# Expert tiles: first weights loaded alone into eight buffers, norm vectors and first bias read from a table on chip by expert number

## Chip, cores and metric

The kernel runs on one core of one Trainium2 chip. The metric is device time in microseconds (us). Engines are called TensorE (PE in the rows, its weight loads PEld), VectorE (DVE), ScalarE (ACT), GpSimd (POOL) and SyncE (SP); SP here only issues transfers.

## What is computed

Three layers on `x` of shape (4, 32, 32, 128), that is 4 sequences of 1024 tokens with 128 channels, all in float32:

```
layer 0   mLSTM block: up = x W_up', causal conv of width 4, q/k/v in blocks of 4, gates,
          decayed causal attention over 1024 tokens, 8 heads of 32, head norm, gate, W_down
layer 1a  attention over the 4 sequences (causal, softmax of tanh(x fc_w + fc_b) . score_w)
layer 1b  mixture of experts, 8 experts, 2 for each token:
          h = norm(row) * ln_g[e] + ln_b[e]
          y = gelu(h W1[e] + b1[e]) W2[e] + b2[e]          (128 -> 512 -> 128)
          out = row + sum over the token's two experts of weight * y
```

## The kernel before, in words

The tokens go through in eight blocks of 128 places (T = 8), the four sequences side by side. Each block runs layer 0 (exponents, scores, values of eight heads), then, one to four blocks later, the attention over the sequences and the router. POOL scatters each block's rows, twice each, into `expert_rows` in memory, sorted by expert (`scatter`).

Then come 72 expert tiles of 128 rows, nine rounds of eight, named (round, place) or by number, so that tile 25 is (3,1). The list of tiles is made in three parts, when four, six and eight blocks are scattered; tiles 0 to 39 (rounds 0 to 4) are written out and interleaved by hand with the last blocks' work, round 5 is written out too, and the rest are loops. Each engine runs its own list in order:

- SP loads a tile's rows (`rows`, `load_rows`, line 403) and its weights (`weights`, `load_weights`, line 407). Each needs a number from the tile table: the first row (`row_of`, line 397) or the expert (`expert_of`, line 400), loaded into a register. A row load waits until the tile eight places earlier has been sent (`y_sent`, eight row buffers). A weight load waits for the gelu of the tile four places earlier (`gelu_done`, four buffers of `w1p`). In the loop `feed` issues the weights of tile i and the rows of tile i+2.
- TensorE turns the rows (`turn_in`, line 1238), makes the first product (`hidden`, line 1250) and the second (`result`, line 1264). Its order is: turn of i+2, first product of i, result of i-1.
- VectorE scales and shifts the turned rows (`inputs`, line 2002), adds the second bias (`y_sum`, line 2011) and weighs (`y_scale`, line 2021). ScalarE does gelu (line 785), in four pieces.
- POOL sends the result to `expert_out` (`send`, line 2475). At the end SP waits for all sends, loads `expert_out`, VectorE sums and ScalarE's queue stores.

The weights travel packed: `expert_pack`, made in memory at the start, holds for each expert W1 (512 columns), the four columns of b1 and the two norm vectors, 518 columns in all; `inputs` and gelu read the vectors from the tile's own weight buffer:

```
w = w1p[:, u % WBUFS, :]
v.tensor_scalar(xeT[:, u % WBUFS, :], pS[u % 2][:, 0:ROWS], w[:, F + FK:F + FK + 1],
                w[:, F + FK + 1:F + FK + 2], ALU.mult, ALU.add)
```

The second weights `w2` and bias `b2b` of all experts lie on chip and are already addressed by an expert number: a round's eight numbers are packed into one word of three bits each (`doneby`), loaded once a round (`early`, `round_`) and taken apart with shifts.

In the blocks, VectorE's list (`step`) holds among others `weigh` (scores times decay), `norm_a` and `norm_b` (head norm), `softmax_in` (of the attention over sequences), whose exponential on ScalarE stands ahead of the attention's rows (line 698), which TensorE turns (line 1138). `tail_rows` on SP stores nine blocks of empty rows behind the experts' rows before the last part of the list.

Of the kernel before, what the change touches and what calls it, by code (L numbers as in the profile page):

```python
# [27 lines left out]
P = 128  # L28
B = 4
C = 128  # L30
# [28 lines left out]
PACK = F + FK + 2  # L59
# [45 lines left out]
def block_kernel(nc, a, out):  # L105
    ctx = ExitStack()
    with ctx:
# [16 lines left out]
        pack = nc.dram_tensor("expert_pack", [E, P, PACK], F32).ap()  # L124
# [38 lines left out]
        w1p = sb("w1p", [P, WBUFS, PACK])  # L163
# [102 lines left out]
        tex = sb("tex", [1, 1 + MOE_TILES])  # L266
# [4 lines left out]
        doneby = sb("doneby", [1, ROUNDS], I32)  # L271
        power = sb("power", [1, UNROLL])
# [89 lines left out]
        def _(sp):  # L362
# [22 lines left out]
            sp.dma_start(pack[:, :, 0:F], a["L1_ffn_W1"]).then_inc(sem("packed"), 16)  # L385
# [4 lines left out]

            with nc.allow_non_contiguous_dma(reason="small weights, once"):
                taken(sp, None, "lnT")
                taken(sp, None, "b1")
                sp.dma_start(pack[:, :, F:].rearrange("e p c -> p e c"), small[:, :, :]).then_inc(sem("packed"), 16)
# [20 lines left out]
            def weights(r, u):  # L415
                i = UNROLL * r + u
                after(sp, "gelu_done", i - WBUFS + 1)
                load_weights(expert_of(i), u)

            def list_known(k):  # L420
                if k == 0:
                    sp.wait_ge(sem("packed"), 16 * 2)
                sp.wait_ge(sem("list_made"), 2 * (k + 1))
# [19 lines left out]
            def feed(r, u, more):  # L443
                i, v = UNROLL * r + u, (u + 2) % UNROLL
                more = more or u < UNROLL - 2
                e = expert_of(i)
                row = row_of(i + 2) if more else None
                sp.wait_ge(sem("gelu_done"), i - WBUFS + 1)
                load_weights(e, u)
                if more:  # L450
                    sp.wait_ge(sem(f"y_sent{v}"), 16 * SUBS * (r + (0 if u < 6 else 1)))
                    load_rows(row, v)

            list_known(0)
            rows_landed(0)
# [6 lines left out]
            rows(0, 4)  # L462
            rows(0, 5)
            weights(0, 2)
            rows(0, 6)
            weights(0, 3)
            rows(0, 7)
            weights(0, 4)
            weights(0, 5)
            weights(0, 6)  # L470
# [8 lines left out]
            weights(1, 3)  # L479
            rows(1, 4)  # L480
            rows(1, 5)
            weights(1, 4)
            rows(1, 6)
            weights(1, 5)
            weights(1, 6)
            weights(1, 7)
            weights(2, 0)
            rows(1, 7)
            rows(2, 0)
            rows(2, 1)  # L490
            weights(2, 1)
            weights(2, 2)
            rows(2, 2)
            rows(2, 3)
            list_known(1)
            weights(2, 3)
            weights(2, 4)
            weights(2, 5)
            rows(2, 4)
            rows(2, 5)  # L500
            rows(2, 6)
            weights(2, 6)
            weights(2, 7)
            rows(2, 7)
            rows_landed(1)
            rows(3, 0)
            rows(3, 1)
            weights(3, 0)
            weights(3, 1)
            weights(3, 2)  # L510
            rows(3, 2)
            weights(3, 3)
            rows(3, 3)
            rows(3, 4)
            weights(3, 4)
            weights(3, 5)
            rows(3, 5)
# [6 lines left out]
            weights(4, 0)  # L524
            rows(4, 2)
            weights(4, 1)
            rows(4, 3)
            weights(4, 2)
            list_known(2)
            rows(4, 4)  # L530
            weights(4, 3)
            tail_rows()
            weights(4, 4)
            weights(4, 5)
            rows(4, 5)
            rows_landed(2)
            rows(4, 6)
            weights(4, 6)
            rows(4, 7)
            rows(5, 0)  # L540
            weights(4, 7)
            rows(5, 1)
            rows(5, 2)
            rows(5, 3)
            rows(5, 4)
            weights(5, 0)
            weights(5, 1)
            weights(5, 2)
            rows(5, 5)
            weights(5, 3)  # L550
            for u in range(WBUFS, UNROLL):
                feed(EARLY_ROUNDS, u, True)
            with sp.Fori(EARLY_ROUNDS + 1, ROUNDS - 1) as r:
# [14 lines left out]
        def _(act):  # L568
# [194 lines left out]
            def inputs(r, u):  # L763
                i = UNROLL * r + u
                act.wait_ge(sem("rows_turned"), i + 1)
                act.wait_ge(sem(f"weights_loaded{u}"), 16 * (r + 1))
                w = w1p[:, u % WBUFS, :]
                nc.scalar.activation(xeT[:, u % WBUFS, :], pS[u % 2][:, 0:ROWS], ACT.Identity, bias=w[:, F + FK + 1:F + FK + 2],
                                     scale=w[:, F + FK:F + FK + 1]).then_inc(sem("inputs_ready"), 1)
# [9 lines left out]
            def gelu(r, u):  # L779
# [115 lines left out]
            gelu(0, 0)  # L895
            gelu(0, 1)
            gelu(0, 2)
            route_rows(T - 3)
            gelu(0, 3)
            attn_tanh(T - 2)  # L900
            gelu(0, 4)
            rows_turned(T - 3)
            gelu(0, 5)
            attn_exp(T - 2)
            attn_rows(T - 1)
            gelu(0, 6)
            attn_turned(T - 1)
            route_exp(T - 3)
            gelu(0, 7)
            send_rows(T - 3)  # L910
            gelu(1, 0)
            gelu(1, 1)
            gelu(1, 2)
            route_rows(T - 2)
            attn_tanh(T - 1)
            gelu(1, 3)
            rows_turned(T - 2)
            gelu(1, 4)
            gelu(1, 5)
            attn_exp(T - 1)  # L920
            route_exp(T - 2)
            gelu(1, 6)
            gelu(1, 7)
            send_rows(T - 2)
            gelu(2, 0)
            gelu(2, 1)
            route_rows(T - 1)
            gelu(2, 2)
            rows_turned(T - 1)
            gelu(2, 3)  # L930
            route_exp(T - 1)
            gelu(2, 4)
            gelu(2, 5)
            send_rows(T - 1)
            gelu(2, 6)
            gelu(2, 7)
            gelu(3, 0)
            gelu(3, 1)
            gelu(3, 2)
            gelu(3, 3)  # L940
            gelu(3, 4)
            gelu(3, 5)
            gelu(3, 6)
            gelu(3, 7)
            gelu(4, 0)
            gelu(4, 1)
            gelu(4, 2)
            gelu(4, 3)
            gelu(4, 4)
            gelu(4, 5)  # L950
            gelu(4, 6)
            gelu(4, 7)

            with act.Fori(EARLY_ROUNDS, ROUNDS) as r:
                for u in range(UNROLL):
                    gelu(r, u)
# [8 lines left out]
        def _(pe):  # L965
# [275 lines left out]
            def hidden(r, u):  # L1241
# [7 lines left out]
                for k in range(FK):  # L1249
                    last = mm(pA[u % 2][:, ROWS * k:ROWS * k + ROWS], w1p[:, u % WBUFS, P * k:P * k + P],  # L1250
                              xeT[:, u % WBUFS, :], start=True, stop=True)
# [17 lines left out]
            def early(r):  # L1269
                if r == 0:  # L1270
                    pe.wait_ge(sem("w2_loaded"), 16 * E)
                pe.wait_ge(sem("experts_packed"), 1 + (r >= LISTS[1][0] // UNROLL))
                return pe.value_load(doneby[0:1, r:r + 1], min_val=0, max_val=E ** UNROLL - 1)
# [133 lines left out]
            first0 = early(0)  # L1407
# [6 lines left out]
            hidden(0, 1)  # L1414
            result(0, 0, first0 & (E - 1))
# [1187 lines left out]
```

## Time and profile before

| | us |
|---|---|
| median of three runs | 636.83 |
| lowest, highest | 633.12, 644.49 |
| the profiled execution, its own time | 636.76 |
| its span, first to last instruction | 634.9 |
| mean granted TensorE clock in it | 0.911 of full speed |

The span holds three stretches: tables and transposes up to about 45 us, the eight blocks up to about 385 us with the first tiles behind them, and the tiles up to 612 us; the rest is the final sum. Times in rows count from the span's start.

### The profile page before, as it was taken

Reading aid. Unit: us, or ns where it says so; the run is one execution under the profiler, and the core shown is the slowest. Engines: PE = TensorE matmul, PEld = TensorE weight load, DVE = VectorE, ACT = ScalarE, POOL = GpSimd, SP = SyncE. Lnnn points to the kernel's source line nnn. Section 1 sums busy time; section 2 is a strip of 40 time slices with the busy share of each in tenths; the row PEclk is TensorE's granted clock in tenths of the full one; section 3 lists DMA queues with packets and bytes.
Section 4 is the critical chain, followed back from the end, with each engine's and each line's share of the span. In section 5 each row is a group of like instructions: output and inputs, shape, how many; then the busy total and the mean of one; then the engine's idle time right before and its main releaser. Section 6 shows DMA issues by size and latency. Waiting matters only on the chain.

```text
span 634.9 us, 13666 instructions
## 1 busy us (share of the span) xinstructions
PE 506.2 (80%) x4080; PEld 410.2 (65%) x4081; DVE 404.9 (64%) x1332; ACT 335.5 (53%) x871; POOL 254.5 (40%) x272
## 2 busy tenths in 40 slices
PE   6558999989989998898899768777769647888840
PEld 4434867768666775685777647677668546777740
DVE  7433577785967988889888868776663123333326
ACT  4064666585755765757467355675644323444420
POOL 7402004150332315625735382657775332333340
PEclk9578899989989999899899886988989968999985
DMA  7920000000000000000000014335545545455539
GB/s 168 257 44 1 2 0 2 2 1 1 2 2 1 2 1 19 14 6 18 18 18 1 24 45 120 105 106 148 144 135 143 140 115 152 132 147 157 157 98 344
DMA packets 46002, 47.47 MB, mean 75 GB/s; under 512 B 9015, under 2 KB 32457, under 8 KB 45936
## 3 DMA queue, kind: packets, MB, share of 16 engines
q1 hardware_dynamic: 35696, 35.58, 21.5%
q0 software_dynamic: 4352, 8.47, 3.8%
q10 hardware_dynamic: 5888, 2.62, 1.5%
q8 instruction: 33, 0.54, 0.3%
q14 instruction: 33, 0.27, 0.2%
HBM read 35.46 MB, written 13.80 MB: 78 GB/s over the span
## 4 chain that ended last, share of the span: by engine, by line
PE 29%; DVE 17%; issue 16%; DMA 12%; ACT 9%; POOL 8%; SPq 8%; DVEq 1%; POOLq 0%; ACTq 0%
DMA expert_out<-xT 5%; PE pO L1118 4%; DMA w1p<-expert_pack 3%; POOL expert_rows L2452 3%; PE pS L1096 3%; PE pG L1024 2%; DVE cacc L1653 2%; DVE PT L1711 2%; SPq L400 2%; PE pA L1250 2%; PE pG L1040 2%; DMA ktok<-expert_out 2%; SPq L397 2%; PE pG L1059 2%; DMA xT<-expert_rows 2%
## 5 line engine op out<-in xcount | busy, mean ns | idle before, releaser
L785 ACT ACTIVATE xT<-pA,w1p 128x128 f32<-128x128 f32 x288 | 81.7, 368 | 98.1 <-PE pA L1250 98.1
L2475 POOL DMA_INDIRECT expert_out<-xT x72 | 70.4, 977 | 95.3 <-DVE xT L2021 82.9
L1250 PE MATMUL pA<-xT,w1p 128*128 128x128 f32 x576 | 84.1, 292 | 7.5 <-DVE xT L2002 7.4
L1264 PE MATMUL pO<-w,xT 128*128 x576 | 80.4, 285 | 5.3 <-ACT xT L785 5.3
L1250 PEld LDWEIGHTS pA<-xT,w1p 128*128 128x128 f32 x576 | 75.1, 203 | 11.2 <-DVE xT L2002 9.7
L2002 DVE TENSOR_SCALAR xT<-pS,w1p 128x128 f32<-128x128 f32 x72 | 29.3, 408 | 81.6 <-DMA w1p<-expert_pack 69.4
L1264 PEld LDWEIGHTS pO<-w,xT 128*128 128x128 f32 x576 | 73.8, 201 | 6.4 <-issue 6.2
L2452 POOL DMA_INDIRECT expert_rows<-xrow,slot x64 | 64.5, 1007 | 27.9 <-issue 17.1
L1118 PEld LDWEIGHTS pO<-vext,PT 128*128 128x128 f32 x512 | 64.4, 195 | 8.0 <-DVE PT L1711 3.4
L1118 PE MATMUL pO<-vext,PT 128*128 128x64 f32 x512 | 64.2, 274 | 1.9 <-DVE PT L1711 1.9
L1711 DVE TENSOR_TENSOR PT<-pS,D 128x512 f32<-128x512 f32 x64 | 43.3, 685 | 20.3 <-PE pS L1096 18.5
L2445 POOL TENSOR_TENSOR var<-var,mhalf 128x16 f32<-128x16 f32 x16 | 47.2, 2959 | 14.0 <-DVE var L1751 14.0
L2445 POOL TENSOR_TENSOR rs<-rs,mhalf 128x4 f32<-128x4 f32 x16 | 16.3, 1022 | 90.4 <-DVE rs L1836 52.8
L1238 PE MATMUL pS<-ident,xT 128*128 128x128 f32 x72 | 22.4, 313 | 37.3 <-DMA xT<-expert_rows 24.9
L681 ACT ACTIVATE D<-pA 128x512 f32<-128x512 f32 x64 | 38.4, 600 | 22.5 <-PE pA L1087 11.8
L2432 POOL TENSOR_TENSOR vs<-vext,gtok 128x1056 f32<-128x1056 f32 x7 | 13.8, 1965 | 77.1 <-ACT gtok L675 69.2
L1653 DVE SCALAR_TENSOR_TENSOR cacc<-xm,convw,cacc 128x512 f32<-128x512 f32 x48 | 38.5, 801 | 6.7 <-ACT cacc L600 5.1
L1238 PEld LDWEIGHTS pS<-ident,xT 128*128 128x128 f32 x72 | 10.8, 150 | 43.7 <-DMA xT<-expert_rows 31.9
L1096 PEld LDWEIGHTS pS<-qT,xact 32*128 32x128 f32 x512 | 31.8, 190 | 10.9 <-issue 9.3
L1096 PE MATMUL pS<-qT,xact 32*128 32x128 f32 x512 | 38.0, 288 | 0.0
L1024 PE MATMUL pG<-xT,wupT 128*128 128x512 f32 x64 | 34.2, 644 | 2.5 <-DVE x L1774 2.1
L2011 DVE TENSOR_TENSOR xT<-pO,b2b 128x128 f32<-128x128 f32 x72 | 20.9, 290 | 22.8 <-PE pO L1264 20.2
(313 smaller groups left out, 1076.7 us busy)
## 6 DMA issues: line engine op xcount, KB each, us to landing
w1p<-expert_pack SPq DMA_DIRECT2D x72, 259.0 KB, 2.8
xT<-expert_rows SPq DMA_DIRECT2D x72, 65.0 KB, 2.3
x_tok<-in_x SPq DMA_DIRECT2D x8, 256.0 KB, 6.4
expert_pack<-in_L_ffn_W SPq DMA_DIRECT2D x1, 2048.0 KB, 12.0
w<-in_L_ffn_W SPq DMA_DIRECT2D x8, 256.0 KB, 7.9
xT<-expert_out SPq DMA_DIRECT2D x4, 512.0 KB, 5.0
out<-x_tok ACTq DMA_DIRECT2D x8, 256.0 KB, 6.4
expert_out<-xT POOLq DMA_INDIRECT x72
```

The source lines that it names most:

```text
L681: nc.scalar.activation(D[:, h % 2].rearrange("p b i -> p (b i)"), pA[h % 2][:, :], ACT.Exp).then_inc(sem("decay_ready"), 1)
L785: nc.scalar.activation(hidT[u % 2][:, k, :], pA[u % 2][:, ROWS * k:ROWS * k + ROWS], ACT.Gelu, bias=w1p[:, u % WBUFS, F + k:F + k + 1]).th ...
L1024: mm(bank[:, :], wupT[:, of, :], xT[:, :, P * t:P * t + P], start=True, stop=True).then_inc(written, 1)
L1096: last = mm(pS[k][:, P * b:P * b + P], xact2[t % 2][q:q + DH, f, b, :], qT2[t % 2][q:q + DH, f, b, :], start=True, stop=True)
L1118: last = mm(pO[b // 2][:, o:o + OS], PT[:, h % 2, b, :], vext2[t % 2][:, w:w + OS], start=False, stop=(h % HPH == HPH - 1), skip_group_che ...
L1250: last = mm(pA[u % 2][:, ROWS * k:ROWS * k + ROWS], w1p[:, u % WBUFS, P * k:P * k + P], xeT[:, u % WBUFS, :], start=True, stop=True)
L1264: last = mm(o, hidT[u % 2][:, k, P * j:P * j + P], w2[:, bass.ds(e, 1), k, :].rearrange("p e c -> p (e c)"), start=(k == 0), stop=(k == FK ...
L1653: v.scalar_tensor_tensor(cacc[:, f], xm2[t % 2][:, f, :, k:k + P], convw[:, f, k:k + 1], cacc[:, f], ALU.mult, ALU.add).then_inc(sem("tap_ ...
L1711: v.tensor_tensor(PT[:, h % 2].rearrange("p b i -> p (b i)"), pS[h % 2][:, :], D[:, h % 2].rearrange("p b i -> p (b i)"), ALU.mult).then_i ...
L2445: g.tensor_tensor(ap, ap, mhalf[:, 0:n], ALU.pow).then_inc(sem(done), 1)
L2452: g.indirect_dma_start(xs, bass.IndirectOffsetOnAxis(slot[:, k, b:b + 1].bitcast(U32), 0), xrow[:, b, k, :], None).then_inc(sem(f"scattere ...
L2475: g.indirect_dma_start(y2, bass.IndirectOffsetOnAxis(xin[u // 4][:, u % 4, j, C + 1:C + 2].bitcast(U32), 0), yout[:, u % OUTS, j, :], None ...
```

## The change

The weight transfer brings W1 alone, straight from the input (512 columns), into eight buffers instead of four; a buffer counts as free when TensorE has made the first product of the tile eight places earlier (`hidden_ready`). `expert_pack` and its staging go. The norm vectors and b1 are read from `small`, a table [128, 8, 6] on chip that was made anyway, at an address made from the expert number, by VectorE in `inputs` and by ScalarE in gelu. For this each round's numbers are packed three times (`mineby` of the round itself, `aheadby` two tiles ahead, `doneby` one behind), ScalarE loads a word for each round, and VectorE loads two in the loop. `inputs` no longer waits for the weights; `hidden` does, as before.

SP's list changes: weights now stand ahead of rows; the loop, which now has three rounds, issues the weights of tile i and then the rows of tile i; `tail_rows` stands after the rows of (3,7) instead of after the weights of (4,3). The lists of VectorE and POOL are written anew, in the blocks too; TensorE's only in the places of `early`.

```diff
-        w1p = sb("w1p", [P, WBUFS, PACK])
+        w1p = sb("w1p", [C, UNROLL, F])
...
-                sp.dma_start(w1p[:, u % WBUFS, :], pack[bass.ds(e, 1)].rearrange("e p c -> p (e c)")
+                sp.dma_start(w1p[:, u, :], a["L1_ffn_W1"][bass.ds(e, 1)].rearrange("e d f -> d (e f)")
...
             def weights(r, u):
                 i = UNROLL * r + u
-                after(sp, "gelu_done", i - WBUFS + 1)
+                after(sp, "hidden_ready", i - UNROLL + 1)
                 load_weights(expert_of(i), u)
...
             rows(3, 7)
+            tail_rows()
             weights(3, 7)
+            weights(4, 0)
...
-                    feed(r, u, True)
-            for u in range(UNROLL):
-                feed(ROUNDS - 1, u, False)
+                    i = UNROLL * r + u
+                    e = expert_of(i)
+                    row = row_of(i)
+                    sp.wait_ge(sem("hidden_ready"), i - UNROLL + 1)
+                    load_weights(e, u)
+                    sp.wait_ge(sem(f"y_sent{u}"), 16 * SUBS * r)
+                    load_rows(row, u)
...
-            def gelu(r, u):
+            def gelu(r, u, e):
...
-                                         bias=w1p[:, u % WBUFS, F + k:F + k + 1]
+                                         bias=small[:, bass.ds(e, 1), k:k + 1].rearrange("p e c -> p (e c)")
...
-            def inputs(r, u):
+            def inputs(r, u, e):
...
-                dve.wait_ge(sem(f"weights_loaded{u}"), 16 * (r + 1))
-                w = w1p[:, u % WBUFS, :]
-                v.tensor_scalar(xeT[:, u % WBUFS, :], pS[u % 2][:, 0:ROWS], w[:, F + FK:F + FK + 1],
-                                w[:, F + FK + 1:F + FK + 2], ALU.mult, ALU.add).then_inc(sem("inputs_ready"), 1)
+                v.tensor_scalar(xeT[:, u % WBUFS, :], pS[u % 2][:, 0:ROWS],
+                                small[:, bass.ds(e, 1), FK:FK + 1].rearrange("p e c -> p (e c)"),
+                                small[:, bass.ds(e, 1), FK + 1:FK + 2].rearrange("p e c -> p (e c)"), ALU.mult, ALU.add
+                                ).then_inc(sem("inputs_ready"), 1)
```

VectorE's list at the start of a block's step, and POOL's in the tail:

```diff
                 if now:
                     weigh(t, 0)
-                if one:
-                    norm_a(t - 1, 0)
-                if four:
-                    route_logits(t - 4)
-                if now:
                     weigh(t, 1)
...
                 if one:
                     norm_b(t - 1, 0)
                 if three:
                     softmax_in(t - 3)
+                if four:
+                    route_logits(t - 4)
...
                     qprime(t + 1, 1)
+                if now:
+                    norm_a(t, 0)
...
             mix_rstd(T - 4)
+            skipped(T - 1)
+            head_rstd(T - 1, 0)
+            attn_rstd(T - 2)
             scatter(T - 5, 1)
...
+            send(2, 0)
             scatter(T - 2, 0)
-            send(2, 0)
             scatter(T - 2, 1)
             send(2, 1)
```

## Rows read from the trace of the kernel before

**Rows 1.** Windows: busy us (and instructions) of each engine, clock, DMA share, GB/s.

```profile
core 0: us, PE busy (x) PEld busy (x) DVE busy (x) ACT busy (x) POOL busy (x), PEclk, DMA share, GB/s
505.00:515.00 10.00, 0.27 (x3) 0.08 (x1) 1.24 (x5) 0.62 (x3) 0.03 (x1) 0.67 0.37 100
538.00:612.00 74.00, 62.33 (x501) 57.47 (x500) 27.68 (x89) 33.57 (x118) 29.10 (x30) 1.00 0.52 141
```

**Rows 2.** Waits, all engines: us in total, times, longest us.

```profile
DVE xT L2002 <- DMA w1p<-expert_pack: 69.4, 39, 10.2
...
PEld pS L1238 <- DMA xT<-expert_rows: 31.9, 20, 9.9
```

**Rows 3.** The page's DMA issues: count, KB each, us from issue to landing.

```profile
w1p<-expert_pack SPq DMA_DIRECT2D x72, 259.0 KB, 2.8
xT<-expert_rows SPq DMA_DIRECT2D x72, 65.0 KB, 2.3
```

**Rows 4.** Waits of SP's own queue: us in total, times, longest us.

```profile
SPq L400 <- ACT xT L785: 24.8, 12, 5.4
SPq L397 <- DMA expert_out<-xT: 19.4, 7, 4.9
```

**Rows 5.** SP's timeline, first row loads and the loop: start, length (of a run).

```profile
375.54 3.69 SPq L403 DMA_DIRECT2D xT<-expert_rows  x4
...
570.33 0.34 SPq L407 DMA_DIRECT2D w1p<-expert_pack  x1
...
580.11 0.33 SPq L407 DMA_DIRECT2D w1p<-expert_pack  x1
```

**Rows 6.** TensorE's timeline over one tile's pitch, unstalled.

```profile
538.03 0.27 PE L1238 MATMUL pS<-ident,xT 128*128 128x128 f32 x1
538.14 1.06 PE L1250 MATMUL pA<-xT,w1p 128*128 128x128 f32 x8
...
539.93 0.27 PE L1238 MATMUL pS<-ident,xT 128*128 128x128 f32 x1
...
540.93 1.06 PE L1264 MATMUL pO<-w,xT 128*128 x8
```

**Rows 7.** POOL's send of tile 43 (timeline), a send to its landing (chain).

```profile
543.75 0.97 POOL L2475 DMA_INDIRECT expert_out<-xT  x1 [0.93 <-DVE xT L2021]
...
577.46 3.22 DMA expert_out<-xT
```

**Rows 8.** SP's timeline around row load 25, the tails and the last weights.

```profile
460.75 9.09 SPq L403 DMA_DIRECT2D xT<-expert_rows  x3
...
501.01 8.30 SPq L438 DMA_DIRECT2D expert_rows<-tail  x8
...
510.54 1.48 SPq L407 DMA_DIRECT2D w1p<-expert_pack  x2
...
602.26 1.42 SPq L407 DMA_DIRECT2D w1p<-expert_pack  x2
```

**Rows 9.** TensorE's last instructions, timeline.

```profile
610.59 1.15 PE L1264 MATMUL pO<-w,xT 128*128 x8 [0.42 <-ACT xT L785]
```

**Rows 10.** ScalarE's gelu of tile 43, timeline.

```profile
539.24 1.14 ACT L785 ACTIVATE xT<-pA,w1p 128x128 f32<-128x128 f32 x4 [0.76 <-PE pA L1250]
```

**Rows 11.** Instructions by line, lines 2011 and 2032: count, ns least/median/most, first and last start.

```profile
L2011 DVEq ALU_OP  x134: 40/45/57, 394.5 to 610.3; - x134
L2011 DVEq FUSED_REGOPS  x72: 57/57/71, 394.6 to 611.8; - x72
...
L2032 DVEq TENSOR_LOAD <-doneby x5: 304/318/556, 383.7 to 469.6; - x5
```

**Rows 12.** Timeline of block 4's start, then TensorE's waits from 100 to 345 us.

```profile
215.44 1.96 POOL L2432 TENSOR_TENSOR vs<-vext,gtok 128x1056 f32<-128x1056 f32 x1 [2.38 <-ACT gtok L673]
215.50 1.94 DVE L1745 TENSOR_TENSOR nsq<-nrm 128x16 f32<-128x16 f32 x1
...
218.86 0.15 DVE L1797 COPY esc<-pG 128x4 f32<-128x4 f32 x1
...
PE pG L1138 <- ACT hnm L698: 8.3, 5, 2.6
```

More of the change, by code:

```diff
@@ L58 @@
 EARLY_ROUNDS = LISTS[2][0] // UNROLL
-PACK = F + FK + 2
 SKIP = 1 << 20
@@ L388, in _ @@
                              ).then_inc(sem("w2_loaded"), 16)
[L391 to L394, printed above, removed]
             def row_of(i):
@@ L441, in tail_rows @@
                              bc(tail[:, :], 1, SUBS)).then_inc(sem("tails_written"), 16)
[L443 to L452, printed above, removed]
+            rows_landed(0)
             list_known(0)
-            rows_landed(0)
             rows(0, 0)
@@ L462, in _ @@
             rows(0, 4)
+            weights(0, 2)
             rows(0, 5)
-            weights(0, 2)
             rows(0, 6)
             weights(0, 3)
-            rows(0, 7)
             weights(0, 4)
             weights(0, 5)
+            rows(0, 7)
             weights(0, 6)
@@ L1986, in list_out @@
                     dve.wait_ge(sem("last_known"), 1)
-                listed = tex[:, o + first:o + behind].rearrange("p (r u) -> p r u", u=UNROLL)
-                chain(v.tensor_tensor(ydig[:, a:z, :], listed, bc(power[:, :], 1, z - a), ALU.mult))
-                chain(v.tensor_reduce(doneff[:, a:z], ydig[:, a:z, :], AX.X, ALU.add))
-                v.tensor_copy(doneby[:, a:z], doneff[:, a:z]).then_inc(sem("experts_packed"), 1)
+                for word, o in ((mineby, 1), (aheadby, 3), (doneby, 0))[0:3 if k == 2 else 1]:
+                    listed = tex[:, o + first:o + behind].rearrange("p (r u) -> p r u", u=UNROLL)
+                    chain(v.tensor_tensor(ydig[:, a:z, :], listed, bc(power[:, :], 1, z - a), ALU.mult))
+                    chain(v.tensor_reduce(doneff[:, a:z], ydig[:, a:z, :], AX.X, ALU.add))
+                    v.tensor_copy(word[:, a:z], doneff[:, a:z]).then_inc(sem("experts_packed"), 1)
             def tails():
@@ L2098, in step @@
                     gated(t - 1, 1)
+                if now:
+                    weigh(t, 6)
                 if three:
@@ L2169, in _ @@
             norm2(T - 1, 0)
+            attn_bias(T - 2)
+            norm_b(T - 1, 1)
             router(T - 4)
+            norm2(T - 1, 1)
+            gated(T - 1, 0)
             first0 = early(0)
-            norm2(T - 1, 1)
-            inputs(0, 0)
-            first1 = early(1)
-            gated(T - 1, 0)
+            inputs(0, 0, first0 & (E - 1))
+            inputs(0, 1, (first0 >> (EBITS * 1)) & (E - 1))
+            places(T - 4)
             softmax_out(T - 3)
-            gated(T - 1, 1)
@@ L2202, in _ @@
-            inputs(0, 7)
+            y_scale(0, 4)
             route_logits(T - 3)
-            y_scale(0, 4)
             softmax_in(T - 2)
@@ L2481, in step @@
                 nxt, one = t + 1 < T, 0 <= t - 1 < T
-                two, four, five = 0 <= t - 2 < T, 0 <= t - 4 < T, 0 <= t - 5 < T
-                if four:
-                    mix_rstd(t - 4)
-                    row_scale(t - 4)
-                if five:
-                    scatter(t - 5, 0)
+                two, three, four, five = 0 <= t - 2 < T, 0 <= t - 3 < T, 0 <= t - 4 < T, 0 <= t - 5 < T
                 if one:
@@ L2491, in step @@
                     attn_rstd(t - 2)
+                if four:
+                    row_scale(t - 4)
                 if nxt:
```

447 lines of the change are left out of this document (226 added, 221 removed).

## The prediction

> **What bounds the kernel now.** I read the slices of the page first. TensorE is busy nine tenths or more through the eight blocks (about 45 to 385 us) and only seven or eight tenths in the expert tiles (385 to 612 us), so the tiles are where time lies open. The windows say how much: in 538 to 612 us, where nothing but tiles runs, TensorE works 62.33 of 74 us, and in 505 to 515 us 0.27 of 10 [rows 1]. The list of waits names the culprit as it seems: VectorE, which normalises a tile's rows with the vectors that travel inside the weight transfer, waits 69.4 us in 39 places for that transfer, and TensorE's turning of the rows waits 31.9 us for the row transfer [rows 2]. But a transfer is late either because it takes long or because it starts late. It lands in 2.8 us (weights) and 2.3 us (rows) [rows 3], no more than a tile and a half, so I went to the queue that starts it.
>
> SP's own waits come next: 24.8 us for the gelu that frees one of four weight buffers, 19.4 us for a result that has been sent [rows 4]. Then its pace where it waits for nothing. Four row loads stand 3.69 us from first start to last end, so one costs (3.69 - 0.34) / 3 = 1.12 us of SP: a register load from the table, its arithmetic, the issue. In the loop a pair of weights and rows comes every (580.11 - 570.33) / 4 = 2.45 us [rows 5]. TensorE without a stall needs 539.93 - 538.03 = 1.90 us for a tile [rows 6]. **So in the tiles SP's queue is slower than TensorE**: 2.23 us (unrolled) or 2.45 us (loop) against 1.90. Whatever SP waits for is lost unless it has run ahead; this is what the change has to be priced by, not the 69.4 us.
>
> **The weights part of the change.** Each tile still costs SP one weight and one row issue with two register loads, so the pace stays at 1.12 and 2.45 us. I take zero for the issue itself (the transfer shrinks from 259 to 256 KB). What goes is the wait for gelu of tile i-4; in its place stands the wait for the first product of tile i-8, which TensorE has behind it long before. Then the wait for sent results is late next. Behind it on SP stands every later load, and for these TensorE.
>
> How far does that wait hold? From the first product of tile 43 (538.14) to POOL's start of its send (543.75) are 5.61 us, and the send lands 3.22 us after its start [rows 6, 7]; 2.3 us for the rows' landing [rows 3] and some 0.2 us at SP make 11.3 us, and the rows are turned two tiles ahead of their product. The ring over eight row buffers closes in 11.3 + 2 x 2.45 = 16.2 us, against 8 x 2.45 = 19.6 us that SP needs: some 3 us of slack, so after the mixed stretch SP should not wait.
>
> In the mixed stretch it does. Before row load 25, (3,1), SP stood until 460.75 + 9.09 - 0.34 = 469.50 [rows 8], for a send that POOL had queued behind the scatters of block T-2. The change leaves that scatter ahead of that send, so I keep this instant. The waits for gelu ahead of it are then mostly replaced by waits for sends; I take nothing for them, between 6 us gained (rows that stood behind such a wait come earlier) and 6 us lost (POOL's moved scatter of block T-5 now starts behind two square roots, and first rows with it).
>
> After it the queue can be counted out. In the new order 26 weights and 26 rows are issued by then (two weights more than before), and 46 of each are left. Unrolled: 2 x 22 x 1.12 = 49.1 us (1.117 unrounded). Loop, now three rounds: 24 x 2.45 = 58.8 us. Tail rows: nine stores, 510.54 - 501.01 = 9.5 us [rows 8]. Sum 117.4 us, so the last load, now a row load, starts at 586.9. It lands 2.3 us later; then TensorE has the turn, products 69 to 71 and results 68 to 71, about 7.2 us at its pitch of 0.95 for each half tile with the last gelu between (1.14 us [rows 10]). It ends at about 596.6. Before, it ended at 610.59 + 1.15 = 611.7 [rows 9], SP's last load starting at 602.26 + 1.42 - 0.33 = 603.4 [rows 8]. **That is 15.1 us.** The drain is 1.4 us longer than now, as rows need two tiles of lead and weights none; it is in the sum. Bounds: nothing gained (SP meets as many waits), and 21 with the 6 us above.
>
> The tails keep their 9.5 us of SP. They now stand ahead of row load 32, so TensorE runs out of turned rows at product 31 and idles about as long as in 505 to 515 us [rows 1]. I don't count this stall as cured; what is gained is that SP comes to it earlier: eleven loads after row load 25, at 469.5 + 12 x 1.12 = 482.9 instead of 501.0 us, with ten loads more left behind it (81 for 71).
>
> **The table part.** Scale, offset and first bias are now read from `small` at an address made from the expert number. VectorE does this already for the second bias: 1.9 operations of 45 ns and one of 57 ns for each tile [rows 11]. With two digits' work and one address each, `inputs` gets 2 x 45 + 2 x 57 = 0.20 us, gelu 2 x 45 + 4 x 57 = 0.32 us. What hides the latter: gelu of tile 43 ends at 539.24 + 1.14 = 540.38, its result starts at 540.93 [rows 6, 10], so 0.55 us lie idle even at TensorE's best pitch, more at SP's. VectorE is a third busy there (27.68 of 74 us [rows 1]). I take zero; if none were hidden it would be 72 x 0.52 = 37 us, and below zero it can't go, as nothing else gets shorter. Each round's word of expert numbers costs ScalarE nine loads and VectorE five more, 0.32 us each [rows 11], 4.5 us in all beside work; zero. The Trainium skill (DMA: Bandwidth & Descriptors, Latency and other measured facts) puts the floor of such a load at about 600 ns; the rows have half of that, and by the page's figure the fourteen would be an estimated 8.4 us, still beside other work. The staging of the packed weights in memory that goes, with its two waits on SP, lies ahead of the blocks, where SP has nothing else to do until the first tiles: zero.
>
> **The order part.** VectorE's list is rewritten in every block. What I can price: the softmax's input moves ahead. In block 4, `norm_a`'s square started at 215.50 and took 1.94 us, ending with POOL's scaling of the values (215.44 + 1.96); second weighing, `norm_b` and `softmax_in` stood behind it, and the last began at 218.86 [rows 12]. Behind that stand ScalarE's exponential and rows of the attention, and TensorE's turn of them: 8.3 us of waiting in five places [rows 12]. Now `norm_a` runs at the end of the step before. Yet `norm_b` ends with a sum of two small tiles on chip, of the same kind as the square, and would now meet POOL: then `softmax_in` starts at about 217.44 + 0.17, 1.2 us earlier. If the sum passes freely, it follows the weighing at once, and at most the whole wait goes. I take 1.2 us in each of the four blocks with a softmax, **4.8 us**, between 0 and 8.3; the row nearest to the moved sum is the delayed square. The Trainium skill (SBUF — State Buffer, Who interferes with whom) says that VectorE and GpSimd share one pair of ports under an exclusive lock, taken also by a VectorE operation with both inputs in that memory; the 1.94 us agree. By that rule 4.8 us, without it 8.3.
>
> **Sum.** The profiled run took 636.76 us, span 634.9 and 1.9 around it; the median is 636.83. 636.8 - 15.1 - 4.8 = **617 us**.
>
> **The rivals.** (1) The queue waits on: SP's waits for sends [rows 4] don't shrink, since POOL's sends stay behind its scatters and in the loop SP keeps half a dozen waits; half of the 15.1 us, nothing from the order: 636.8 - 7.5 = 629 us. For it: two thirds of SP's wait for sends is in the mixed stretch, which the change leaves. Against it: in the loop VectorE now does a result's sum at once instead of behind a late weight transfer, which shortens the ring. (2) Slower: the address arithmetic runs on the engines' own time. ScalarE stops between the gelu pieces, and the product-gelu-result chain gets 0.52 us in each tile. It decides from the point at which gelu eats the 0.55 us before its result; all 72 tiles so, 617 + 37 = 654 us. Against it: on VectorE, sum and scaling already follow each other without a gap of that size. (3) The eight buffers do nothing at all, as SP, at 2.45 us, never gets eight ahead: then only the order is left, 632 us; I count it with (1).
>
> **How the numbers follow.** Forecast 617 (608 to 624): 0.62; below that, with the mixed stretch faster: 0.05; (1) and (3), 625 to 640: 0.25; (2) and its like, above 649: 0.08. About 2% is what a measurement of this kernel can tell from no change, 12.7 us, so faster is below 624: 0.67, same 0.25, slower 0.08. The range that leaves out no more than 2 in 10 goes from 603 (both upper bounds nearly reached) to 640.
>
> **What would show it.** Right: VectorE's wait for w1p gone; SP without waits after row load 25, pace 2.45 us in the loop, last load near 587 less what the blocks gave; TensorE's gap now ahead of the turn of tile 32; TensorE's wait for the attention rows down by about half. Wrong: SP waiting for sends in the loop; gelu groups of four longer than 1.5 us; row load 25 later than now; a loop pace below 2.2 us, which would say that SP was not the bound.

## The result, and the profile after

| kernel | median, us | lowest to highest | runs | profiled run, us | its span |
|---|---|---|---|---|---|
| before | 637.01 | 632.73 to 644.89 | 20 | 636.76 | 634.9 |
| changed | 630.16 | 626.61 to 639.68 | 20 | 631.60 | 629.8 |

The ratio is 0.9899 (95% interval 0.9871 to 0.9927): about 6.4 us are gained, a third of the 20 forecast. Ratios leave disturbed runs out, medians don't, so the two can differ by some microseconds.

**Blocks.** The changed kernel's POOL and VectorE timelines at the start of block 4, then TensorE's wait for the attention rows from 100 to 345 us; they answer to [rows 12].

```profile
213.73 1.97 POOL L2432 TENSOR_TENSOR vs<-vext,gtok 128x1056 f32<-128x1056 f32 x1 [1.25 <-ACT gtok L660]
...
212.30 0.17 DVE L1745 TENSOR_TENSOR nsq<-nrm 128x16 f32<-128x16 f32 x1
...
214.91 0.82 DVE L1751 TENSOR_TENSOR var<-var,nsq 128x16 f32<-128x16 f32 x1
215.65 0.15 DVE L1797 COPY esc<-pG 128x4 f32<-128x4 f32 x1
...
PE pG L1138 <- ACT hnm L685: 4.1, 6, 1.2
```

The square takes 0.17 us where it took 1.94. The sum that follows the weighing now meets POOL: 0.82 us, ending at 215.73 with POOL's scaling (215.70). `softmax_in` starts 1.92 us after that scaling where it started 3.42 us after it, and TensorE's wait has halved, 8.3 to 4.1 us. This is the forecast's step, 1.5 us long where 1.2 were forecast. The Trainium skill (SBUF — State Buffer, Who interferes with whom) has the rule that such a sum waits out GpSimd's hold on the shared ports, and the 0.82 us agree.

**SP's queue.** Its waits in the changed kernel, in all, then behind row load 25 alone (468.7 to 595.9 us); columns: us in total, times, longest. They answer to [rows 4].

```profile
SPq L391 <- DMA expert_out<-xT: 33.6, 13, 15.0
...
SPq L406 <- DMA expert_out<-xT: 5.0, 1, 5.0
SPq L394 <- PE pA L1250: 0.8, 4, 0.2
...
SPq L391 <- DMA expert_out<-xT: 6.4, 5, 1.7
```

The 24.8 us for gelu are gone, and the wait for sends has grown, in these lines from 19.4 [rows 4] to 33.6 us; with the few waits at other lines, and without the final ones, from 25.8 to 38.6 us. So about half of the 24.8 us came back as waits for sends. VectorE's 69.4 us for weights [rows 2] are gone too; its first places are now TensorE's results and turned rows:

```profile
DVE xT L2011 <- PE pO L1264: 49.4, 44, 2.7
DVE xT L2000 <- PE pS L1238: 32.4, 15, 12.5
```

SP's timeline (start, length): row load 25, the tails, two turns of the loop and the last row load; answering to [rows 5, 8].

```profile
468.67 3.94 SPq L397 DMA_DIRECT2D xT<-expert_rows  x3
...
485.58 8.54 SPq L430 DMA_DIRECT2D expert_rows<-tail  x8
494.16 0.43 SPq L432 DMA_DIRECT2D expert_rows<-tail  x1
495.50 1.50 SPq L401 DMA_DIRECT2D w1p<-in_L_ffn_W  x2
...
569.52 0.33 SPq L401 DMA_DIRECT2D w1p<-in_L_ffn_W  x1
...
571.94 0.33 SPq L401 DMA_DIRECT2D w1p<-in_L_ffn_W  x1
...
595.54 0.33 SPq L397 DMA_DIRECT2D xT<-expert_rows  x1
```

Row load 25 stands where it stood (468.67, before 469.50). Within a round the loop's pace is 571.94 - 569.52 = 2.42 us; from weight load 48 (536.57) to 71 (595.02) it is 58.45 / 23 = 2.54, as each of the two turns to a new round costs some 0.4 us more and a few other tiles cost up to 0.8 more. The last load starts at 595.54.

TensorE's timeline around its gap and at its end, answering to [rows 9], and its windows over the gap, just behind it and over the loop, answering to [rows 1].

```profile
500.83 0.47 PE L1238 MATMUL pS<-ident,xT 128*128 128x128 f32 x1 [10.70 <-DMA xT<-expert_rows]
501.10 1.92 PE L1250 MATMUL pA<-xT,w1p 128*128 128x128 f32 x8
...
605.38 1.15 PE L1264 MATMUL pO<-w,xT 128*128 x8 [0.65 <-DVE xT L2011]
```

```profile
489.00:501.00 12.00, 1.30 (x12) 1.11 (x11) 0.19 (x1) 1.14 (x4) 4.88 (x6) 0.63 0.47 122
501.00:506.00 5.00, 5.00 (x25) 5.00 (x26) 1.51 (x6) 1.14 (x4) 0.99 (x1) 0.52 0.63 156
506.00:516.00 10.00, 10.00 (x89) 9.81 (x89) 4.21 (x15) 5.70 (x20) 3.94 (x4) 1.00 0.56 151
538.00:606.00 68.00, 57.75 (x457) 52.50 (x456) 25.87 (x79) 30.79 (x108) 26.52 (x27) 1.00 0.49 138
```

The gap before 515 us is now one before 501, ahead of the turn of tile 32. In the loop TensorE works 57.75 of 68 us, 85%, against 62.33 of 74, 84%: the tiles are hardly denser than they were.

Gelu, changed (answers to [rows 10]): the group of four is as long as before.

```profile
561.67 1.14 ACT L778 ACTIVATE xT<-pA,small 128x128 f32<-128x128 f32 x4 [1.71 <-PE pA L1250]
```

**Where the time went.** Three marks cut a run into stages: the start of block 6 (POOL's last scaling of values), row load 31 (the last ahead of the tails in the changed order) and the end of TensorE's last result. All rows of this table are read off the same way, from POOL's, SP's and TensorE's timelines.

| kernel | start of block 6 | to row load 31 | from there to the end | end |
|---|---|---|---|---|
| before | 301.3 | 183.9 | 126.5 | 611.7 |
| changed | 298.9 | 185.5 | 122.1 | 606.5 |
| e1, ring of four undone | 298.8 | 188.8 | 143.4 | 631.0 |
| e2, block order undone | 297.4 | 191.7 | 123.1 | 612.2 |
| e3, more SP loads | 299.0 | 187.7 | 147.0 | 633.7 |
| e4, packed word | 293.1 | 186.0 | 113.1 | 592.2 |
| e5, tails moved | 294.5 | 187.5 | 112.9 | 594.9 |
| e6, sends first | 294.2 | 190.5 | 122.9 | 607.6 |
| e7, more ScalarE loads | 294.5 | 187.4 | 125.6 | 607.5 |
| e9, before with eight buffers | 300.3 | 184.3 | 126.3 | 610.9 |
| e10, before with block order | 294.0 | 181.5 | 127.3 | 602.8 |
| e11, word, tails, loop written out | 298.7 | 187.0 | 105.3 | 591.0 |

For the profiled pair: -2.4 in the blocks, +1.6 in the mixed stretch, -4.4 in the rest, together -5.2 = 631.60 - 636.76. The first column also holds a chance of the run: kernels with the same blocks start block 6 at 293 to 294.5 or at 298.7 to 299. In the changed kernel's profile TensorE's granted clock was lower in the first block (0.81 from 45 to 100 us; 0.88 in the kernel before, whose first block took 39.6 us against 42.7 here) and again late (0.92 from 255 to 299 us). So the blocks' gain is better read from e10, whose first block took 39.7 us. POOL's scaling in the blocks (count, ns, first and last start), before, changed, e10:

```profile
L2432 POOL TENSOR_TENSOR vs<-vext,gtok x7: 1962/1965/1968, 58.8 to 301.3; 128x1056 f32<-128x1056 f32 x7
```

```profile
L2432 POOL TENSOR_TENSOR vs<-vext,gtok x7: 1963/1966/1973, 59.1 to 298.9; 128x1056 f32<-128x1056 f32 x7
```

```profile
L2429 POOL TENSOR_TENSOR vs<-vext,gtok x7: 1963/1966/1969, 59.0 to 294.0; 128x1056 f32<-128x1056 f32 x7
```

That is 7.3 us for the order, at an equal start. All traces say the same without the first block: from the start of block 1 to that of block 6 the old order takes 202.5 to 202.9 us (before, e2, e9) and the new one 195.3 to 197.3 us (the changed kernel and the eight other traces with it in the table). Of e10's 7.3 us, 3.2 stand at TensorE's wait for the attention rows (6.6 us before, 3.4 in e10, from 98 to 294 us); the rest isn't put down to a cause here.

**The hand-over.** From the start of block 6 to the first row load it takes 74.2 us before, 71.2 in e10 and 79.1 in the changed kernel. That load needs the second half of block T-5's scatter, four transfers on POOL; the first of them, in e10 and then in the changed kernel:

```profile
357.81 1.04 POOL L2449 DMA_INDIRECT expert_rows<-xrow,slot  x1 [0.20 <-issue]
```

```profile
370.61 1.06 POOL L2452 DMA_INDIRECT expert_rows<-xrow,slot  x1 [0.18 <-issue]
```

In e10 it starts 63.8 us after block 6, in the changed kernel, where POOL's new list puts further square roots ahead of it, 71.7 us after it, and the first row load follows 7.4 and 7.3 us behind. So the new list costs 7.9 us there against e10. At row load 31, 4.0 us of it are left (185.5 against 181.5); behind that load the changed kernel is 5.2 us shorter than e10 (122.1 against 127.3). No run separates what of buffers, table and SP's order gives these 5.2 us.

### The profile page after: what moved, and what is told of

Its sections match the earlier page's. It is cut to its first block, busy times and chain, and to the rows that moved or that the text cites. A ratio compares the mean times of both kernels' runs of the same rounds, so it can differ in the third digit from the quotient of the medians.

```text
span 629.8 us, 14305 instructions
## 1 busy us (share of the span) xinstructions
PE 508.3 (81%) x4080; PEld 411.1 (65%) x4081; DVE 402.3 (64%) x1338; ACT 335.3 (53%) x872; POOL 252.6 (40%) x272
## 3 DMA queue, kind: packets, MB, share of 16 engines
q1 hardware_dynamic: 33616, 33.23, 19.4%
## 4 chain that ended last, share of the span: by engine, by line
PE 37%; issue 13%; DVE 12%; SPq 12%; ACT 9%; POOL 9%; DMA 7%; DVEq 1%; POOLq 0%; ACTq 0%
PE pO L1118 5%; PE pG L1024 4%; PE pS L1096 3%; SPq L394 3%; SPq L391 3%; DMA expert_out<-xT 3%; POOL expert_rows L2452 3%; PE pO L1264 3%; DMA xT<-expert_rows 3%; PE pA L1250 2%; SPq L401 2%; SPq L397 2%; PE pG L1059 2%; PE pG L1198 2%; PE pA L1084 2%
## 5 line engine op out<-in xcount | busy, mean ns | idle before, releaser
L778 ACT ACTIVATE xT<-pA,small 128x128 f32<-128x128 f32 x288 | 81.7, 367 | 98.3 <-PE pA L1250 98.2
L2475 POOL DMA_INDIRECT expert_out<-xT x72 | 71.2, 989 | 93.0 <-DVE xT L2021 84.4
L1264 PE MATMUL pO<-w,xT 128*128 x576 | 81.7, 287 | 8.7 <-ACT xT L778 6.9
L1264 PEld LDWEIGHTS pO<-w,xT 128*128 128x128 f32 x576 | 73.4, 200 | 11.6 <-issue 10.7
L2452 POOL DMA_INDIRECT expert_rows<-xrow,slot x64 | 63.0, 984 | 32.5 <-issue 17.7
L1118 PEld LDWEIGHTS pO<-vext,PT 128*128 128x128 f32 x512 | 65.8, 199 | 5.6 <-issue 2.0
L2445 POOL TENSOR_TENSOR var<-var,mhalf 128x16 f32<-128x16 f32 x16 | 46.7, 2922 | 40.1 <-DVE var L1751 39.6
L2000 DVE TENSOR_SCALAR xT<-pS,small 128x128 f32<-128x128 f32 x72 | 29.5, 410 | 48.8 <-PE pS L1238 32.4
L1711 DVE TENSOR_TENSOR PT<-pS,D 128x512 f32<-128x512 f32 x64 | 43.3, 687 | 27.1 <-PE pS L1096 25.8
L2445 POOL TENSOR_TENSOR rs<-rs,mhalf 128x4 f32<-128x4 f32 x16 | 17.8, 1114 | 79.0 <-DVE rs L1787 47.7
L668 ACT ACTIVATE D<-pA 128x512 f32<-128x512 f32 x64 | 38.3, 599 | 19.6 <-PE pA L1087 13.9
L1024 PE MATMUL pG<-xT,wupT 128*128 128x512 f32 x64 | 35.8, 670 | 5.2 <-DVE x L1774 4.7
```

Source lines behind the costliest of these rows:

```text
L668: nc.scalar.activation(D[:, h % 2].rearrange("p b i -> p (b i)"), pA[h % 2][:, :], ACT.Exp).then_inc(sem("decay_ready"), 1)
L1024: mm(bank[:, :], wupT[:, of, :], xT[:, :, P * t:P * t + P], start=True, stop=True).then_inc(written, 1)
L1118: last = mm(pO[b // 2][:, o:o + OS], PT[:, h % 2, b, :], vext2[t % 2][:, w:w + OS], start=False, stop=(h % HPH == HPH - 1), skip_group_che ...
L1264: last = mm(o, hidT[u % 2][:, k, P * j:P * j + P], w2[:, bass.ds(e, 1), k, :].rearrange("p e c -> p (e c)"), start=(k == 0), stop=(k == FK ...
L1711: v.tensor_tensor(PT[:, h % 2].rearrange("p b i -> p (b i)"), pS[h % 2][:, :], D[:, h % 2].rearrange("p b i -> p (b i)"), ALU.mult).then_i ...
L2445: g.tensor_tensor(ap, ap, mhalf[:, 0:n], ALU.pow).then_inc(sem(done), 1)
```

## The experiments

Ratios are to the kernel before, which ran beside each.

**e1: the ring of four, undone.**

```diff
-                after(sp, "hidden_ready", i - UNROLL + 1)
+                after(sp, "gelu_done", i - WBUFS + 1)
...
-                    sp.wait_ge(sem("hidden_ready"), i - UNROLL + 1)
+                    sp.wait_ge(sem("gelu_done"), i - WBUFS + 1)
```

> The changed kernel with one thing undone: a weight load again waits for the gelu of the tile four before, instead of the product of the tile eight before; buffers, table and orders stay. Theory A (the eight buffers took a wait off SP, and are worth about the 5 us by which TensorE's end moved): SP's wait for gelu comes back at some 15 to 25 us, and the time goes from 630 to 634 to 638 us. By the forecast's own term of 15 us: 645 us. Rival (the buffers do nothing, since sends or SP's pace hold the loads back anyway, and the gain came from the order): 629 to 631 us.

Measured 656.07 us, ratio 1.0239 (1.0149 to 1.033). All three numbers were too small: in the new order the wait is worth some 26 us. Behind row load 25 SP waits 18.0 us in 18 places in the loop and 7.3 us ahead of it, where the old order waits 1.5 us. The likely reason is in the order, though no run separates it: there the rows of tile i+2 went out behind weight load i; here the rows of tile i do, so a weight load that waits for gelu holds back rows that TensorE needs at once. The new order needs the eight buffers; it doesn't follow that they are a gain.

**e2: the block order, undone.** VectorE's and POOL's `step` are those of before, the lists behind the blocks those of the change.

> The changed kernel with the order of VectorE's and POOL's work inside a block put back as it was before; everything from the last block on stays as changed. By the forecast's term for the order, 4.8 us, the time is 635 us, and TensorE's wait for the attention rows in the blocks is about twice that of the changed kernel. Theory A (the order moved the start of the tiles by some 2 us, and the sends in the mixed stretch then take even that back): the blocks end about 2 us later, row load 25 stands within 2 us of 468.7, time 629 to 632 us. Rival (the order is the whole gain of the change): 636 us or more.

Measured 640.43 us, ratio 1.0042 (1.001 to 1.0074). The order was worth more than either theory said, by this run 10 us, and the rival stands. But the run mixes two orders at the hand-over (191.7 us to row load 31 where 185.5 and 183.9 were), so it makes the part too large; e10 has it clean.

**e3: two more register loads a tile on SP, in the last 24 tiles.**

```diff
                     row = row_of(i)
+                    expert_of(i)
+                    row_of(i)
```

> The changed kernel with the two register loads of each of the last 24 tiles issued twice on SP (the second results unused). Theory A (SP's queue sets the pace of the loop): two loads of about 0.32 us and their address arithmetic, some 0.7 us a tile, all on the path: 24 x 0.7 = 17 us, 645 to 649 us, loop pace 3.2 us. Rival (the loop is bound elsewhere, by the chain product, gelu, result or by the sends, and SP only keeps step): TensorE's pitch of 1.9 us leaves 0.6 us a tile, so at most 24 x 0.1 = 3 us, 630 to 633 us.

Measured 655.62 us, ratio 1.027 (1.0205 to 1.0335): 25 us more. SP is the bound of the loop, and its pace 3.61 us; a load with its arithmetic costs 0.53 us there, not the 0.35 that I had.

**e4: the expert number as a digit of the round's word.**

```diff
-                    e = expert_of(i)
-                    row = row_of(i)
+                    e = sp.snap((mine >> (EBITS * u)) & (E - 1))
                     sp.wait_ge(sem("hidden_ready"), i - UNROLL + 1)
+                    row = row_of(i)
```

The written-out tiles take their numbers in the same way.

> The changed kernel with SP taking a tile's expert number as a digit of the round's packed word (one register load for eight tiles, then a shift and a mask), instead of a register load for each tile. Theory A (SP's pace is the bound of the loop and of the unrolled tiles behind row load 25, where it doesn't wait for sends): a load of some 0.35 us goes and two operations of some 0.05 us come, 0.25 us a tile; 24 tiles in the loop give 6 us, the 22 unrolled ahead of it up to 5 more: 619 to 624 us, loop pace about 2.25 us. Rival (sends or TensorE's chain bound the tiles): SP waits more for sends instead, 628 to 631 us.

Measured 618.31 us, ratio 0.9685 (0.9611 to 0.976), 12 us below the changed kernel. Pace 2.26 us. SP's timeline within a round, then its waits behind row load 25:

```profile
569.02 0.33 SPq L409 DMA_DIRECT2D w1p<-in_L_ffn_W  x1
569.54 0.33 SPq L405 DMA_DIRECT2D xT<-expert_rows  x1
570.94 0.33 SPq L409 DMA_DIRECT2D w1p<-in_L_ffn_W  x1
...
SPq L391 <- DMA expert_out<-xT: 11.4, 6, 3.9
SPq L405 <- DMA expert_out<-xT: 6.5, 5, 2.6
```

A tile can take SP 1.92 us now, but it waits 6.5 us for sends in the loop, where the changed kernel waits for none. So in this run the ring over eight row buffers closes in about 8 x 2.26 = 18 us; the forecast had 16.2.

**e10: the kernel before with the block order alone.** VectorE's and POOL's `step` of the change; nothing else.

> The kernel before with one thing of the change: VectorE's and POOL's order inside the blocks; from the last block on, and in tables and buffers, it is the kernel before. Theory B (the order part is worth somewhat more than the forecast's 4.8 us: blocks of 39.7 and 41.1 us where they took 42.6 and 42.6, some 6.5 us over four blocks, and the tiles pass it on): 629 to 632 us. Forecast's term: 632 us. Rival (the tiles' own waits for sends take the blocks' gain back, as row load 25 stood at nearly the same instant before and after): 635 to 637 us.

Measured 629.26 us, ratio 0.9866 (0.9818 to 0.9913): 8.5 us (5.5 to 11.6). That is as much as the whole change gains, and the rival, that the tiles take it back, falls.

**e9: the kernel before with eight buffers alone.**

```diff
-        w1p = sb("w1p", [P, WBUFS, PACK])
+        w1p = sb("w1p", [P, UNROLL, PACK])
...
-                after(sp, "gelu_done", i - WBUFS + 1)
+                after(sp, "gelu_done", i - UNROLL + 1)
...
-                sp.wait_ge(sem("gelu_done"), i - WBUFS + 1)
+                sp.wait_ge(sem("gelu_done"), i - UNROLL + 1)
```

> The kernel before with one thing of the change: eight weight buffers instead of four, a load waiting for the gelu of the tile eight before; the packed transfer, SP's own order of loads and all other orders are those of before. By the forecast's weights term (15 us, on the ground that SP's wait for gelu is path): about 622 us. Theory B (in the order of before, SP issues a row load ahead of its use by two tiles and its wait for gelu mostly falls where it would wait for sends or where its own pace binds; the buffers alone are worth 3 us or less): 633 to 637 us, SP's wait for gelu gone and its wait for sends grown by most of the 25 us. Rival C (the buffers are worth what they were in the changed order when taken away, 26 us): 611 us.

Measured 636.11 us, ratio 0.9983 (0.9946 to 1.002): nothing that can be told from zero, and 3.4 us at most. SP's waits by place, first of the kernel before ahead of row load 25 (390 to 469.6 us), then of e9 ahead of its own (390 to 468.4):

```profile
SPq L400 <- ACT xT L785: 23.6, 11, 5.4
SPq L397 <- DMA expert_out<-xT: 13.0, 4, 4.9
SPq L412 <- DMA expert_out<-xT: 1.7, 1, 1.7
```

```profile
SPq L397 <- DMA expert_out<-xT: 35.0, 8, 9.5
SPq L412 <- DMA expert_out<-xT: 2.8, 1, 2.8
SPq L400 <- ACT xT L785: 0.6, 2, 0.3
```

The sums are 38.3 and 38.4 us: the wait has changed its name and nothing else. And 23.6 of the 24.8 us lay ahead of row load 25.

**e5: the tails on ScalarE's queue.** SP's `tail_rows` keeps the store at the fixed address, ahead of the first tile; VectorE's `tails()` comes right behind `list_places(2)`; `rows_landed(2)` stands ahead of `rows(5, 0)`.

```diff
             gelu(3, 0, first3 & (E - 1))
+            tail_rows(0)
             gelu(3, 1, (first3 >> (EBITS * 1)) & (E - 1))
+            tail_rows(1)
...
```

> The changed kernel with the nine stores of tail rows off SP's stretch: eight go to ScalarE's queue, one after each gelu of tiles 24 to 31, the ninth, at a fixed address, to SP before the first tile; VectorE makes their addresses some items earlier, and SP's wait for the stores stands ahead of row load 40, where it is first needed. Theory A (SP's queue is what the tiles wait for): the 9.9 us of stores and the two waits for sends that follow them (2.9 us) go, less up to 4 us that SP waits for sends instead: 618 to 623 us, TensorE's gap ahead of the product of tile 31 gone. Rival (ScalarE's gelu is held by the stores, 0.7 to 1.1 us each in eight tiles, or the sends bind there anyway): 626 to 631 us.

Measured 621.6 us, ratio 0.9737 (0.9676 to 0.9798), 8.6 us below the changed kernel. TensorE's wait for rows, e5:

```profile
PE pS L1249 <- DMA xT<-expert_rows: 21.8, 26, 2.8
```

Its longest is 2.8 us where it was 10.7. The two waits for sends didn't go (SP waits 7.8 us for sends behind row load 25, in the changed kernel 6.4).

**e6: sends ahead of scatters.**

```diff
-            scatter(T - 4, 0)
-            scatter(T - 4, 1)
             send(0, 2)
             send(0, 3)
             send(0, 4)
+            scatter(T - 4, 0)
+            scatter(T - 4, 1)
...
-            scatter(T - 2, 0)
-            scatter(T - 2, 1)
             send(2, 1)
+            scatter(T - 2, 0)
+            scatter(T - 2, 1)
```

> The changed kernel with POOL's order altered in two places: the sends of tiles 2 to 4 go ahead of the scatters of block T-4, and the send of tile 17 ahead of those of block T-2 (these rows are needed only by tiles 24 and 40 on). Theory B (SP's longest waits are for sends that are ready and queued behind scatters): row load 10 goes out some 6 to 8 us earlier than 420 and row load 25 up to 5 earlier than 468.7; time 624 to 628 us. Rival (the blocks' own chain, held by the one buffer for scattered rows, then ends later and the sends behind the later scatters with it; what is gained at one send is lost at the next): 629 to 633 us.

Measured 633.44 us, ratio 0.9947 (0.9906 to 0.9987): no gain over the changed kernel. This run started block 6 at 294.2, 4.7 us earlier than the changed kernel's profile, so the row loads are counted from there: row load 10 went out 10.3 us earlier (111.0 against 121.3) and row load 25 2.4 us earlier, but row load 31 5.0 us later (190.5 against 185.5), as SP waits 10.9 us for sends between the last two where it waited 3.5. The rival holds: what comes early at one send is waited for at the next. That the last blocks' rows set the end of the mixed stretch is a likely reason, but isn't shown. In all runs it takes 182 to 192 us to row load 31, whatever SP is given or spared.

**e7: one more register load ahead of each gelu of the last 32 tiles.**

```diff
+                    act.value_load(mineby[0:1, bass.ds(r, 1)], min_val=0, max_val=E ** UNROLL - 1)
                     gelu(r, u, (mine >> (EBITS * u)) & (E - 1))
```

> The changed kernel with one more register load of 0.32 us on ScalarE ahead of each gelu of the last 32 tiles: the price that the forecast gave to the new addresses, a second time. Forecast (hidden in the 0.55 us or more that lie idle ahead of a gelu): 629 to 632 us, groups of four gelu pieces still 1.14 us long. Rival (gelu's own instructions stand on the chain product, gelu, result): 32 x 0.32 = 10 us, 640 us.

Measured 631.79 us, ratio 0.9894 (0.9853 to 0.9936), the changed kernel's 0.9899. The 10 us of the rival are ruled out: by the two intervals such instructions on ScalarE cost some 3 us at most, in 32 tiles (its one profile has 3.5 us more behind row load 31).

**e8: word and tails together.**

> The changed kernel with two edits together: SP takes the expert numbers from the round's packed word, and the tail stores go to ScalarE's queue. Theory B (SP's time behind row load 31 is the path, and both edits take theirs from it): alone they took 11.9 and 8.6 us, together 609 to 613 us, loop pace 2.26 us. Rival (with SP that much earlier the sends bind: the ring over the eight row buffers closes no faster than some 2.2 us a tile): 614 to 619 us, SP's waits for sends over 45 us.

Measured 617.92 us, ratio 0.961 (0.9519 to 0.9701); by the ratio 612 us, by the median 618. The interval holds both theories' numbers, so this run alone tells nothing apart.

**e11: the loop written out as well.**

> As the run before, and SP's loop over the last three rounds written out, with constant waits and constant table addresses (about 1.10 us a row load and 0.85 us a weight load, 1.95 us a tile, instead of 2.26 us). Theory B with SP alone the bound: 24 x 0.3 = 7 us less than the run before, 602 to 606 us. Rival (from a pace of about 2.2 us on the ring of row buffers over the sends, or TensorE's pitch of 1.90 us with its own waits, sets the pace): within 3 us of the run before, SP's waits for sends grown by about 7 us.

Measured 616.47 us, ratio 0.9659 (0.962 to 0.9699). By the ratio that is 615 us, no less than e8: the rival. From row load 31 to the end it takes 105.3 us. If word (9.0 us in that stage) and tails (9.2) simply add, 103.9 would be left without writing the loop out; the profile of e8 (618.45 us) has 105.4 there. So writing the loop out gave nothing. SP's waits behind row load 25:

```profile
SPq L391 <- DMA expert_out<-xT: 22.5, 19, 4.4
SPq L414 <- DMA expert_out<-xT: 0.8, 1, 0.8
```

SP waits for sends in 20 places, 23.3 us, where it waits 19.8 in e8 and 17.9 in e4. With SP's own work out of the way, something else binds: the ring over the sends, or TensorE, which works 51.61 of 55 us from 525 to 580 us; this run doesn't tell the two apart. e4, e5, e8 and e11 all beat both kernels; the intervals of e4, e8 and e11 overlap.

## Why the prediction was wrong

The direction was right; the size was not, and its largest term was wrong. The measured 630.16 us lie outside the forecast's 608 to 624 and inside the wide range of 603 to 640. That it lies inside the wide range is in part luck: the order gave 8.5 us in e10 where 4.8 were forecast, and so made up for some of the weights part.

**The step that failed is "After it the queue can be counted out", the 15.1 us of the weights part.** I counted SP's issues behind row load 25 as if it waited for nothing there, and set the result (117.4 us) against a kernel before that does wait there. SP took 595.54 - 468.67 = 126.9 us:

- 6.4 us are waits for sends in five places, which I had excluded with a slack of 3 us in the ring. All five stand ahead of the loop; in the loop SP waits for none, as forecast. The slack was worked out at the loop's 2.45 us; at the 2.23 us of a written-out tile the same sum leaves 2 us. Before, SP waited 11 us for sends there and 1.5 us for gelu. So most of my 15.1 us had to come from waits that the change doesn't touch. The wait that it does touch lay ahead of row load 25, where I had held the instant fixed myself. Had I asked for SP's waits by stretch, the rows would have said so; e9 shows it.
- 2.2 us are the pace of the loop: 2.45 was read inside a round [rows 5], and the turn from round to round and the slower tiles weren't in it.
- The remaining 0.9 us are in the tails (9.9 for 9.5) and small gaps.

The drain behind the last load took 11.0 us, 1.3 more than said. With the order's 4.8 us, of which this profile shows 0.8 at row load 25, the sum is 9.5 + 1.3 + 4.0 = 14.8 us, to 0.1 us the distance from the forecast's end of TensorE (596.6 - 4.8) to the real one (606.5).

In place of the 15.1 us the runs show nothing for eight buffers by themselves (e9), and for the changed kernel 4.4 us less behind row load 31 with 1.6 us more ahead of it.

**A second step was taken at nothing and wasn't nothing:** POOL's moved scatter of block T-5, for which the prediction allowed up to 6 us lost. It starts the first rows 7.9 us later than in e10, and 4.0 us of that are left at row load 31.

**The order part was right in its mechanism and too small in size.** Each point of it is in the trace: the square free, the sum meeting POOL, `softmax_in` 1.5 us earlier (1.2 forecast), the wait halved. In e10 it comes to 7.3 us at block 6 and 8.5 us (5.5 to 11.6) of time, where I took 4.8 of at most 8.3: from block to block it gains 0.8, 1.5, 1.4, 1.7 and 2.2 us, where I had priced 1.2 in four. It is as much as the change gains: 6.4 us (4.7 to 8.2) for the whole against 8.5 for this part. The rest of the change comes to 2 us of loss, within the intervals, so to nothing clear; in the profiles it loses 4.0 us up to row load 31 and gains 5.2 behind it.

**The table part was right as far as it was tried.** Gelu groups are as long as before, and a further 0.32 us a tile on ScalarE cost some 3 us at most (e7). VectorE's share, 0.20 us a tile, was not tried by itself.

**SP as the bound of the tiles was right**, and shown three times: by what it gets more to do (e3), by what it gets less (e4) and by what moves off it (e5). The conclusion from it was wrong: eight buffers save SP no instruction. The tails' gap moved where I said, ahead of the turn of tile 32.

**The rivals.** The first, 629 us, was the nearest in time, though not as written: it gave half of the weights term and nothing of the order, and e9 and e10 show the reverse. The third, that the buffers do nothing, was right in what comes of it: 632 us with the order at 4.8, and 628 with what e10 measured. Its reason, that SP never gets eight tiles ahead, isn't what e9 shows: there the wait for gelu became a wait for sends. I counted it in with another for a chance of 0.25; it deserved more.

**What stays open**: what the new lists of the tiles cost beside the moved scatter, how e10 would do with eight buffers and the table, and whether an SP order with rows two tiles ahead would use the eight buffers better. None was tried.

## What to carry to other kernels

A wait that is taken off an in-order queue is worth something only if the next wait on that queue isn't standing right behind it: list the waits by stretch, strike out those that the change removes, and see what else holds the same instruction. Where a queue's own pace is the bound, count its instructions: more buffers don't speed it up, fewer register loads do (e4). Never set an ideal count against a measured time: the waits of the kernel before have to stand in both.

## What was not expected of the hardware

- A register load with its address arithmetic cost SP 0.53 us each in the loop (e3), though the load itself takes 0.27 us there (median of line 391).
- After 10.70 us without rows TensorE came back at a granted clock of 0.52 (501 to 506 us), near the lower of its levels (1.2 of 2.4 GHz): eight products took 1.92 us where they took 1.06 before the gap. Here a gap cost more than its length.
- The same blocks started block 6 at 293 or at 299 us, with the clock at 0.89 or 0.81 in the first block. One profile against one profile can be 5 us off in a stage with no change in it.
